# Moving the three-part split of B from a stage of its own into the tile rounds of a scan's first phase

**Profiler page.** One profiled execution on the slowest core, in us unless ns is written; L12 is line 12 of the kernel. 1 busy time (PEld: TensorE's weight loads), 2 busy tenths in 40 slices (PEclk: granted clock), 3 DMA queues, 4 the chain that ended last, 5 costly groups with the idle time before them and its releaser, 6 DMA issues. The chain is left out here.

```text
span 7418.3 us, 307134 instructions
## 1 busy us (share of the span) xinstructions
PE 6124.6 (83%) x108086; PEld 3407.8 (46%) x108086; DVE 5871.9 (79%) x17280; ACT 4709.6 (63%) x15714; POOL 3420.8 (46%) x2161
## 2 busy tenths in 40 slices
PE   6877878688888888888888888885559898898878
PEld 3433434355555555555555555554443333333444
DVE  6768677799999999999999999995646565666766
ACT  3544545699999999999999999992113333332000
POOL 0312213566666666666666666663442122223555
PEclk8576675799999999999999999997779999998887
DMA  2434434677777777777777777778970000000000
GB/s 77 166 102 149 117 112 149 161 147 149 148 148 148 148 147 149 147 148 147 149 148 148 148 147 148 147 148 209 260 196 12 15 13 14 18 11 24 26 27 26
DMA packets 708086, 869.76 MB, mean 117 GB/s; under 512 B 149648, under 2 KB 583712, under 8 KB 682528
## 3 DMA queue, kind: packets, MB, share of 16 engines
q1 hardware_dynamic: 690464, 850.66, 52.2%
q10 hardware_dynamic: 17408, 16.78, 0.6%
HBM read 615.58 MB, written 251.66 MB: 117 GB/s over the span
## 5 line engine op out<-in xcount | busy, mean ns | idle before, releaser
L204 DVE TENSOR_TENSOR ss_state<-ss_decay,ss_state 128x172 f32<-128x172 f32 (+1 forms) x12288 | 3340.9, 335 | 244.2 <-ACT ss_hcopy L165 146.9
L242 PE MATMUL ss_state<-ss_drive,ss_bdiag 128*32 128x172 bf16 (+1 forms) x49152 | 2991.2, 249 | 465.5 <-DVE ss_state L204 307.0
L165 ACT ACTIVATE ss_hcopy<-ss_state 128x172 f32<-128x172 f32 x12285 | 3138.4, 312 | 124.8 <-DVE ss_state L204 32.9
L242 PEld LDWEIGHTS ss_state<-ss_drive,ss_bdiag 128*32 128x32 bf16 x49152 | 1268.9, 93 | 1756.7 <-DVE ss_state L204 999.6
L230 PE MATMUL ss_y<-ss_hcopy,ss_cdiag 128*32 128x86 f32 (+1 forms) x49152 | 1978.3, 237 | 5.0 <-issue 5.0
L147 POOL TENSOR_TENSOR ss_decay<-ss_delta,ss_neg_a 128x1024 f32<-128x1024 f32 x512 | 1212.8, 2369 | 1294.3 <-DMA ss_delta<-scratch_delta 1033.2
L230 PEld LDWEIGHTS ss_y<-ss_hcopy,ss_cdiag 128*32 128x32 f32 x49152 | 1186.4, 108 | 26.8 <-issue 5.7
L132 POOL TENSOR_TENSOR ss_bdiag<-ss_bstream,ss_bmask 48x1024 bf16<-48x1024 bf16 x512 | 966.3, 1887 | 132.6 <-DMA ss_bstream<-scratch_bterm 84.3
L160 ACT ACTIVATE ss_decay<-ss_decay 128x256 f32<-128x256 f32 x2048 | 835.4, 408 | 15.9 <-POOL ss_decay L147 15.9
L382 POOL TENSOR_TENSOR pc_du<-pc_du,pc_dp 128x1024 f32<-128x1024 f32 x128 | 293.0, 2291 | 1026.6 <-ACT pc_dp L436 1026.6
L881 POOL TENSOR_TENSOR at_ev<-at_v,at_er 128x1024 f32<-128x1024 f32 x128 | 241.3, 1895 | 627.6 <-DVE at_er L937 309.4
(11 more groups left out here) (185 smaller groups left out, 6944.4 us busy)
## 6 DMA issues: line engine op xcount, KB each, us to landing
ss_delta<-scratch_delta SPq DMA_DIRECT2D x512, 512.0 KB, 8.2
scratch_drive<-pc_dp SPq DMA_DIRECT2D x128, 768.0 KB, 3.8
ss_drive<-scratch_drive SPq DMA_DIRECT2D x512, 192.0 KB
ss_drive<-scratch_drive SPq DMA_DIRECT2D x512, 128.0 KB
scratch_y<-ss_ysb SPq DMA_DIRECT2D x1024, 64.0 KB
ss_drive<-scratch_drive SPq DMA_DIRECT2D x512, 64.0 KB
md_ys<-scratch_y SPq DMA_DIRECT2D x128, 256.0 KB, 4.4
md_ys<-scratch_y SPq DMA_DIRECT2D x256, 128.0 KB, 4.0
```

Of the source, the lines that this page charges most:

```text
L165: act.activation(flat(hcopy[:,c,(s-1)%HRING,:],c),flat(state[c][(s-1)%2],c),ACT.Copy).then_inc(copied[c],1)
L204: op=dve.tensor_tensor(split(state[c][s%2],c),a,split(state[c][(s-1)%2],c),ALU.mult)
L242: op=pe.matmul(split(state[c][s%2][rows,:],c),bdiag[:,q,t].rearrange("p n g -> p (n g)")[:,rows],of_chunk(drive[:,q,t*DIRS*DH:(t+1)*DIRS*D ...
```

**Timings so far.**

| | us |
|---|---|
| median of 3 executions | 7422.96 (7421.13 to 7425.88) |
| the profiled execution, its time | 7420.09 |
| its span | 7418.3 |
| phase 1, four images | about 0 to 1300 |
| the scan | about 1300 to 5480 |
| merge, attention, experts | about 5480 to 7418 |

**Computes.**

```python
x = group_norm(x)                                  # 4 images of 64x64 tokens, 128 channels
xc, z = split(x @ w_in, 2)                         # 256 channels each
xa = silu(depthwise_conv3x3(xc) + conv_b)
dts, B, C = split(xa_flat @ w_xproj, [8, 8 + 16])  # 40 numbers per token
delta = softplus(dts @ w_dt + b_dt)
xs = [xa_flat, xa_transposed, flip(xa_flat), flip(xa_transposed)]
# scan: h = h * exp(delta * A) + (delta * x) * B ;  y = h . C
# later: y = layernorm(sum of the four directions) * silu(z) @ w_out
```

**Patch.** The first cast of B's chunk, the subtraction, the middle cast and the last subtraction are taken out of the stage ahead of the rounds and put into the rounds, spread over three of them: chunk q gets its first part on ScalarE at the end of round q, its residue on VectorE in round q+1, its middle part on ScalarE at the end of round q+2, and its last part on VectorE in round q+2, before the last two steps of softplus. The last subtraction writes bf16 itself, so that the cast behind it goes. SyncE's stores of B go into the rounds as well, ahead of the stores of delta. The gate stores are issued by SyncE instead of ScalarE, and the two reversed copies are made by VectorE instead of ScalarE.

```diff
         @block.sync
             def store_image(b,last):
-                for k in range(CHUNKS):
-                    wait(sp,b_last,b,2*(k+1))
+                for k in range(TILES//2):
+                    wait(sp,mm_taken,b,GT+k+1)
+                    gate_out[k%2].inc(sp.dma_start(d["gate"][b,2*k*TILE:(2*k+2)*TILE].rearrange("(j t) f -> t j f",t=TILE), gate[:,k%2,:,:]))
+                def store_b(k):
+                    wait(sp,b_last,b,k+1)
                     row=0
                     for i,terms in enumerate((3,2,1)):
...
                     for j in range(max(0,(q-1)*PART_TILES-LAG),q*PART_TILES-LAG): store_tile(j)
+                    if q>1: store_b(q-2)
                     if q<PARTS:
                         wait(sp,v_steps,b,5*q+5)
...
                 for j in range(TILES-LAG,TILES): store_tile(j)
+                store_b(PARTS-1)
...
         @block.scalar
                     wait(act,gate_out[k%2],b,k//2)
                     mm_taken.inc(act.activation(gate[:,k%2,:,:],mm[(GT+k)%2][:,:].rearrange("p (j f) -> p j f",j=2),ACT.Silu))
-                    wait(act,mm_taken,b,GT+k+1)
-                    gate_out[k%2].inc(act.dma_start(d["gate"][b,2*k*TILE:(2*k+2)*TILE].rearrange("(j t) f -> t j f",t=TILE), gate[:,k%2,:,:]))
...
                 silu_rows(0,0,2*TAPS-1); silu_rows(0,1,2*TAPS)
-                wait(act,silus,b,2)
-                turned.inc(act.activation(xr[:,0,:],xa[:,0,::-1],ACT.Copy))
                 silu_rows(1,1,3*TAPS)
-                wait(act,silus,b,3); wait(act,mm_taken,b,CV+PE_CHUNKS)
-                turned.inc(act.activation(xr[:,1,:],xa[:,1,::-1],ACT.Copy))
...
-
+                def b_first(k):
                     wait(act,mm_taken,b,XD+k+1); wait(act,b_out[k%2],b,3*(k//2))
                     b_lead.inc(act.activation(bpart[B_ROW:B_ROW+16,k%2,0,:],xd[B_ROW:B_ROW+16,k*CHUNK:(k+1)*CHUNK],ACT.Copy))
-                    if k: b_middle(k-1)
-                b_middle(CHUNKS-1)
...
                         for j in range((q-1)*PART_TILES+2,q*PART_TILES): parts(j)
+                        if q>1: b_middle(q-2)
+                    if q<PARTS: b_first(q)
                 middle(TILES-1)
+                b_middle(PARTS-1)

         @block.vector
+                wait(dve,silus,b,2)
+                turned.inc(dve.tensor_copy(xr[:,0,:],xa[:,0,::-1]))
+                wait(dve,silus,b,3); wait(dve,mm_taken,b,CV+PE_CHUNKS)
+                turned.inc(dve.tensor_copy(xr[:,1,:],xa[:,1,::-1]))
+                def b_residue(k):
+                    wait(dve,b_last,b,k-1); wait(dve,b_lead,b,k+1)
+                    b_rest.inc(dve.tensor_tensor(bres[B_ROW:B_ROW+16,k%2,:],xd[B_ROW:B_ROW+16,k*CHUNK:(k+1)*CHUNK],bpart[B_ROW:B_ROW+16,k%2,0,:],ALU.subtract))
                 def b_finish(k):
-                    rest=bres[B_ROW:B_ROW+16,k%2,:]
-                    wait(dve,b_mid,b,k+1)
-                    b_last.link(dve,b,dve.tensor_tensor(rest,rest,bpart[B_ROW:B_ROW+16,k%2,1,:],ALU.subtract))
-                    b_last.inc(dve.tensor_copy(bpart[B_ROW:B_ROW+16,k%2,2,:],rest))
-                for k in range(CHUNKS):
-                    wait(dve,b_lead,b,k+1); wait(dve,b_last,b,2*(k-1))
-                    b_rest.inc(dve.tensor_tensor(bres[B_ROW:B_ROW+16,k%2,:],xd[B_ROW:B_ROW+16,k*CHUNK:(k+1)*CHUNK],bpart[B_ROW:B_ROW+16,k%2,0,:],ALU.subtract))
-                    if k: b_finish(k-1)
-                b_finish(CHUNKS-1)
+                    wait(dve,b_mid,b,k+1); wait(dve,b_rest,b,k+1)
+                    b_last.inc(dve.tensor_tensor(bpart[B_ROW:B_ROW+16,k%2,2,:],bres[B_ROW:B_ROW+16,k%2,:],bpart[B_ROW:B_ROW+16,k%2,1,:],ALU.subtract))
...
                     if q: tiles(range((q-1)*PART_TILES+2,q*PART_TILES))
+                    if q: b_residue(q-1)
+                    if q>1: b_finish(q-2)
                     if q<PARTS:
                         wait(dve,l_ready,b,q+1)
...
                 for j in range(TILES-LAG,TILES): last_part(j)
+                b_finish(PARTS-1)
```

More of the change, by code:

```diff
@@ L311, in project_and_convolve @@
         conv=count("conv",3*TAPS); silus=count("silus",3); turned=count("turned",2)
-        b_lead=count("b_lead",CHUNKS); b_rest=count("b_rest",CHUNKS); b_mid=count("b_mid",CHUNKS); b_last=count("b_last",2*CHUNKS)
+        b_lead=count("b_lead",CHUNKS); b_rest=count("b_rest",CHUNKS); b_mid=count("b_mid",CHUNKS); b_last=count("b_last",CHUNKS)
         b_out=[count(f"b_out{n}",CHUNKS//2*3,16) for n in range(2)]; c_out=count("c_out",2,16)
@@ L332, in _ @@
             for dst,name in loads: sp.dma_start(dst,d[name]).then_inc(w_ld,16)
-            for c in (x_in,*b_out,c_out,*delta_out,*dp_out,*skip_out): c.credit(sp)
+            for c in (x_in,*b_out,c_out,*delta_out,*dp_out,*skip_out,*gate_out): c.credit(sp)
             bterm=d["bterm"].rearrange("(x b) n l -> b n x l",b=BATCH)
@@ L382, in _ @@
                     res.inc(pool.tensor_tensor(du[:,j%R,:],du[:,j%R,:],dp[:,j%R,0,:],ALU.subtract))
+                res.done()
         @block.scalar
         def _(act):
-            for c in (mm_taken,std_ready,silus,turned,e_ready,l_ready,hi,mid,b_lead,b_mid,gate_ready,*gate_out): c.credit(act)
+            for c in (mm_taken,std_ready,silus,e_ready,l_ready,hi,mid,b_lead,b_mid,gate_ready): c.credit(act)
             act.wait_ge(w_ld,16*len(loads)); act.wait_ge(borders,1)
@@ L453, in _ @@
                         for j in range((q-1)*PART_TILES+2,q*PART_TILES): parts(j)
+                        if q>1: b_middle(q-2)
+                    if q<PARTS: b_first(q)
                 middle(TILES-1)
+                b_middle(PARTS-1)
         @block.vector
         def _(dve):
-            for c in (norm,dl_taken,conv,b_rest,b_last,v_steps,u_taken,dp_ready,skip_ready): c.credit(dve)
+            for c in (norm,dl_taken,conv,turned,b_rest,b_last,v_steps,u_taken,dp_ready,skip_ready): c.credit(dve)
             dve.wait_ge(w_ld,16*len(loads))
@@ L551, in _ @@
                 for j in range(TILES-LAG,TILES): last_part(j)
-                for c in (norm,dl_taken,conv,b_rest,b_last,v_steps,u_taken,dp_ready,skip_ready): c.done()
+                b_finish(PARTS-1)
+                for c in (norm,dl_taken,conv,turned,b_rest,b_last,v_steps,u_taken,dp_ready,skip_ready): c.done()
         @block.tensor
```

**Forecast.** VectorE's wait ahead of phase 1's rounds was taken as the bound: 35 us won less 25 lost in the rounds, 10 per image, 40 over four images, giving 7383 us; 7325 to 7435 us 8 times in 10.

**Outcome.** Run time went down by 0.68%.

The changed kernel takes 7369.20 us (median of 4 executions, 7368.6 to 7375.35) against 7422.05 us before: a ratio of 0.9932, interval 0.9915 to 0.9949, or 53 us less.

A forecast was written before the change was run, and what follows sets the result against it.

The forecast's parts named there:

- the rounds would begin about 35 us earlier in each image: Phase 1, ahead of the rounds: VectorE's wait for reversed copies and B's chunks goes; rounds begin near 447, not 482.30.
- each round would grow by about 4 us: Rounds of phase 1: softplus starts about 4 us later in six rounds, with the edge rounds about 25 us per image.
- The sum of 10 us an image: Phase 1: 35 us won less 25 us lost per image, 40 us over four images.
- The feared fall of TensorE's clock in the xd chunks: Strongest opposing case: clock drop wins only 22 us, B's stores cost rounds 5 us each; plus 50 us, 7470 us.
- The eight chunks: TensorE's xd chunks ahead of the rounds: all eight made in about 15 us from 429.3.
- The second subtraction was priced at 0.68 us: Rounds of phase 1: VectorE gets two subtractions for B in each round, of 0.68 us.
- the end would be near 7310 us if the wait were hidden: Rounds of phase 1: if the new wait is hidden behind others, the kernel ends near 7310 us.
- the gate stores give nothing: Gate stage of phase 1: stores move to another issuer, but their landing keeps the pace, so nothing is won.
- only phase 1 is touched: Whole kernel: the forecast's opening premise, that the change touches phase 1 alone.

**Why the forecast held, and what stood in it unseen.**

The main cause of the measured 53 us: the two reversed copies left ScalarE. With B and the gate stores moved but the copies on ScalarE, phase 1 was 4.5 us shorter than before; with the copies on VectorE as well it was 37.6 us shorter. ScalarE's two copies took 7.2 us an image ahead of its first copy of the projection to B, C and dts (xd), while TensorE stood waiting for that copy (5.95 us in the second image); VectorE makes them in 4.6 us at a time when it would wait. That is 33 us in four images. With B left where it was, and the copies and gate stores moved, phase 1 was already 30.5 us shorter. The other large part, 13.5 us, came in the scan, which the change doesn't touch.

- That the rounds would begin about 35 us earlier in each image was right: 37.3 us in the second image. The forecast named the copies and B's stage together; 7.3 to 7.7 us of it belong to the copies and about 30 to B.
- That each round would grow by about 4 us, because the last part of B waits for a cast behind the fourth tile, was right in size: 22.2 to 26.4 us, and 26.7 us in the second image where 25 were forecast. The sum of 10 us an image came out at 10.6 in that image, and 37.6 us where 40 were forecast for phase 1. Moving B thus little more than pays for itself: it wins about 30 us an image ahead of the rounds and gives back nearly 27 in them. The feared fall of TensorE's clock in the xd chunks came and was short: behind a wait of 2.65 us the granted clock was 0.50 from 420.2 to 421.5, half of full speed (1.2 GHz of 2.4), and 1.00 again from 423.4 on. The eight chunks took 15.65 us where 15 were forecast.
- One term in that was mis-sized. The second subtraction was priced at 0.68 us and took 1.11, and one softplus step of the first round took 3.06 us for 1.23. Both ran beside GpSimd's subtraction for a tile's drive. In the run in which ScalarE made the middle cast at the start of the round this could be read to the tenth: GpSimd was done at 483.85, and VectorE's last softplus step ended 1.1 us after that. The Trainium skill says of this (SBUF — State Buffer, "SBUF: two separate sides") that VectorE's instruction with two SBUF inputs and a GpSimd instruction that reads SBUF exclude each other, the one that starts first holding the port pair for its whole length. The traces agree: the 3.07 us of that step are 1.97 us of standing and 1.1 us of work.
- That the end would be near 7310 us if the wait were hidden was too hopeful. With the cast made at the start of the round the wait was gone, and the kernel took 7339.73 us: of 2.6 us a round only 1.3 came back, as VectorE then ran into GpSimd.
- That the gate stores give nothing is not refuted: with ScalarE issuing them again the kernel took 7361.68 us, which the intervals don't tell from 7369.20. But phase 1 was 9.2 us shorter in that run, so that SyncE's issue may cost this much. If it does, moving B is worth 4.5 + 9.2 = 13.7 us in four images, an estimate from these two runs; no run moved B alone.
- The step that failed is "only phase 1 is touched", by which all else would keep its time. The scan took 3677.0 us for 3690.5, 13.5 of the 51.5 us between the two profiles, and this is why the kernel ended at 7369 and not at 7383 us. In the five other kernels with part or all of the change the scan took 3673.6 to 3681.8 us. With 44 idle increments alone put ahead of the kernel before, it took 3707.6 us. The traces show what the forecast left out: in the kernel before, one of VectorE's 96 state updates in each loop body of the scan starts 0.118 us late, 14.8 us in all, and in the changed kernel none does. In the kernel with the idle increments two do, and the 12 of them that were added to VectorE's program moved the stall by 12 rows of its trace. So the stall goes by the place of VectorE's code, which any change ahead of the scan can move, and that it fell well here was luck. That it was the moved code which freed the changed kernel's scan follows from this but was not tried by itself, and why VectorE stands at such a place stays open. The Trainium skill (Runtime: NRT & Kernel Launch, "Instruction fetch mechanics") says that a taken branch to code outside of the fetched pages stalls the engine. The stalls here stand inside the loop's body and not where it branches back; no run here shows whether that is it.

**What to carry to other kernels.**

When a change has several parts, price each by what it frees: here the smallest part of the diff, two copies given to an engine that was waiting, carried most of the gain, and the large part did little more than pay for itself. Work moved into a tuned loop costs where it stands and not what it takes: ask which engine has to be done ahead of it, what runs beside it on GpSimd, and what waits behind it. When one wait is taken away, look for the next one within a few us of it before the whole of it is counted as won. When a stretch that was not changed gets shorter or longer, compare it instruction by instruction over all turns of its loop before it is credited to the change.

**What the runs showed of the hardware.**

- The reversed copy of 128x4096 f32 took 2.29 us on VectorE and 3.62 us on ScalarE.
- With forty-four semaphore increments at the start the untouched scan took 17.1 us (0.5%) longer (3690.5 to 3707.6 us), so that a difference of that size outside of the changed code is no sign of a cause in it.
- VectorE stood for 0.105 to 0.118 us at fixed places of its looped program, in every turn of the loop: at one update of 96 in the kernel before, at two, 128 rows of its trace apart, in the one with the idle increments.
- Beside a GpSimd subtraction, VectorE's subtraction of two 128x1024 f32 operands took 3.07 us for 1.23.
- A wait can be worth less than its length: VectorE waited 73.2 us for the cast in phase 1, and taking that away gave 30.7 us, because GpSimd's work had been hidden in it.
